# x kept by tiles, the placing two units behind its rows of ones, 30 dense units in the lead, results summed by three engines

## What was changed

The turned x lies by tiles in place of by rows, so that the rows and columns that the dense matmuls read are contiguous; a new copy on ScalarE, `order_x`, brings a pair of query tiles back into token order. The matmuls that place results stand two units behind the rows of ones that they read, not one, and after the unit's other matmuls. The lead has 30 dense units in place of 27, six more stand among the slot groups, and 13 in place of 22 follow them. Queries begin four units ahead of the slots. ScalarE takes the second half of every slot group's exit. Of the ten routed tiles VectorE sums five as before; for the other five ScalarE multiplies by the weights and GpSimd adds. Two tiles are summed in two units. The last multiply and add of a tile are done by the engine that summed it.

```diff
-LEAD = 27
-ADDS = 4
+LEAD = 30
+AMONG = (5, 8, 11, 14, 17, 20)
...
     for g in range(GROUPS):
         out.append(("slots", g, 0))
-    return out + dense[LEAD:], len(early)
+        if g in AMONG:
+            out.append(dense[LEAD + AMONG.index(g)])
+    return out + dense[LEAD + len(AMONG):], len(early)
...
+        xq = xn[:, :, :].rearrange("p j d -> p (j d)").bitcast(F16).rearrange("p (b g n) -> p b g n", b=2, g=2 * KC)
...
-        exit_by_act = lambda k, h: h == 1 and UNITS[k][1] % 2 == 1 and len(leaves[k]) > 1
+        exit_by_act = lambda k, h: h == 1
...
-        Q_AT = lambda p: EARLY + LEAD + 3 * p
+        Q_AT = lambda p: EARLY + LEAD - 4 + 3 * p
...
         HOT_AT = lambda i: EARLY + 1 + 2 * i
-        HOT_END = HOT_AT(NR - 1) + 2
+        PLACE_AT = lambda i: HOT_AT(i) + 2
+        HOT_END = PLACE_AT(NR - 1) + 1
...
-        ADD_AT = LAST + 8
-        adds_by = lambda k: max(0, min(NR * K, ADDS * (k - ADD_AT + 1)))
+        ADD_AT = LAST + 6
+        TILE_AT = lambda i: ADD_AT + i // 2 * 2
+        by_pool = lambda i: i % 2 == 1
...
+        steps_of = lambda i, k: range((k - TILE_AT(i)) * K // 2, (k - TILE_AT(i) + 1) * K // 2) if 0 <= k - TILE_AT(i) < 2 else ()
...
+        finish_by_pool = lambda j: j not in ROUTED or by_pool(ROUTED.index(j))
...
-        by_quad = lambda a: a[:, :, :, :].rearrange("p h k (c r jj) -> p h k c r jj", c=NCH, jj=J)
+        by_tiles = xh[:, :, :, :].rearrange("p h k (c jj r) -> p h k c jj r", c=NCH, jj=J)
...
             def load_results(i):
                 if i >= KRING:
-                    pool.wait_ge(yk_used, K * (i - KRING + 1))
+                    wait_added(pool, i - KRING)
...
+            def add_weighed(i):
+                j, own = ROUTED[i], yk[:, i % KRING, :, :]
+                pool.wait_ge(yk_weighed, K * pool_tiles(i + 1))
+                nc.gpsimd.tensor_tensor(own[:, 0:3, :], own[:, 0:3, :], own[:, 3:6, :], ALU.add)
+                pool.drain()
+                nc.gpsimd.tensor_tensor(acc[:, j, :], acc[:, j, :], own[:, 0, :], ALU.add)
+                nc.gpsimd.tensor_tensor(own[:, 1, :], own[:, 1, :], own[:, 2, :], ALU.add)
+                pool.drain()
+                nc.gpsimd.tensor_tensor(acc[:, j, :], acc[:, j, :], own[:, 1, :], ALU.add).then_inc(yk_pool, 1)
...
             for k in range(LAST, END):
-                for i in range(adds_by(k - 1) // K, adds_by(k) // K):
-                    if i + KRING < NR:
-                        load_results(i + KRING)
+                for i in range(NR):
+                    if k == TILE_AT(i) + 1 and by_pool(i):
+                        add_weighed(i)
+                for i in range(KRING, NR):
+                    if k == TILE_AT(i - KRING) + 1:
+                        load_results(i)
                 for j in FINISH:
-                    if max(finish_at[j] + 1, LAST) == k:
+                    if max(finish_at[j] + 1, LAST) == k and finish_by_pool(j):
                         finish(j)
...
-                    own = by_quad(xh)[:, :, :, c, :, 2 * (i % 2):2 * (i % 2) + 2].rearrange("p h k r t -> p t (h k) r")
+                    own = xh[:, :, :, 2 * i * P:(2 * i + 2) * P].rearrange("p h k (t r) -> p t (h k) r", t=2)
                     nc.scalar.activation(own, turned(i % 2), ACT.Copy).then_inc(xh_ready, 1)
+            def order_x(p):
+                if p >= 2:
+                    act.wait_ge(q_ready, p - 1)
+                c, part = divmod(p, 2)
+                own = by_tiles[:, :, :, c, :, part * P // 2:(part + 1) * P // 2].rearrange("p h k jj r -> p (h k) r jj")
+                nc.scalar.activation(xq[:, p % 2, :, :].rearrange("p g (r jj) -> p g r jj", jj=J), own, ACT.Copy)\
+                  .then_inc(xq_ready, 1)
...
+            def weigh_result(i, k):
+                if k == 0:
+                    act.wait_ge(yk_landed[i % KRING], 16 * (i // KRING + 1))
+                    act.wait_ge(wk_ready, i // 2 + 1)
+                nc.scalar.activation(yk[:, i % KRING, k, :], yk[:, i % KRING, k, :], ACT.Copy, scale=wk[:, i, k:k + 1])\
+                  .then_inc(yk_weighed, 1)
             def silu_sum(j):
                 f = FINISH.index(j)
                 if j in ROUTED:
-                    act.wait_ge(yk_used, K * (ROUTED.index(j) + 1))
+                    wait_added(act, ROUTED.index(j))
...
                 if f >= 2:
-                    act.wait_ge(rows_ready, f - 1)
+                    wait_rows(act, f - 2)
...
-                        hcols = slice(n * w + q, (n + 1) * w, DENSE[c])
+                        hcols = slice(n * w + q * P, n * w + (q + 1) * P)
...
-                place([i for i in range(NR) if HOT_AT(i) + 1 == k])
...
                 for i in leaving(k):
                     for h in range(i != LAST, len(leaves[i])):
                         second_slots(i, h)
+                place([i for i in range(NR) if PLACE_AT(i) == k])
...
-                for n in range(adds_by(k - 1), adds_by(k)):
-                    add(n)
+                if k == ADD_AT:
+                    dve.wait_ge(shared_out, len(shared_no))
+                for i in range(NR):
+                    if not by_pool(i):
+                        for n in steps_of(i, k):
+                            add(i, n)
+                for j in finishing(k - 1):
+                    if not finish_by_pool(j):
+                        finish(j)
```

More of the change, by code:

```diff
@@ L303, in build @@
         wqlo_ready = sem("wqlo_ready")
+        xq_ready = sem("xq_ready")
         q_ready = sem("q_ready")
@@ L311, in build @@
         sm_ready = sem("sm_ready")
-        yk_used = sem("yk_used")
+        yk_weighed = sem("yk_weighed")
+        yk_dve = sem("yk_dve")
+        yk_pool = sem("yk_pool")
+        wk_ready = sem("wk_ready")
         tz_ready = sem("tz_ready")
-        rows_ready = sem("rows_ready")
+        rows_dve = sem("rows_dve")
+        rows_pool = sem("rows_pool")
         UNITS, EARLY = units()
@@ L368, in build @@
         LAST = unit_at[("slots", GROUPS - 1, 0)]
-        ADD_AT = LAST + 8
-        adds_by = lambda k: max(0, min(NR * K, ADDS * (k - ADD_AT + 1)))
+        ADD_AT = LAST + 6
+        TILE_AT = lambda i: ADD_AT + i // 2 * 2
+        by_pool = lambda i: i % 2 == 1
+        dve_tiles = lambda i: sum(not by_pool(n) for n in range(i))
+        pool_tiles = lambda i: sum(by_pool(n) for n in range(i))
+        steps_of = lambda i, k: range((k - TILE_AT(i)) * K // 2, (k - TILE_AT(i) + 1) * K // 2) if 0 <= k - TILE_AT(i) < 2 else ()
         def sums_at(j):
@@ L375, in sums_at @@
             if j in ROUTED:
-                whole = ADD_AT + (K * (ROUTED.index(j) + 1) + ADDS - 1) // ADDS
+                whole = TILE_AT(ROUTED.index(j)) + 2
             else:
                 whole = last_of[j // J] + 4
-            return max(whole, SM_AT(pair) + 1)
+            return max(whole, SM_AT(pair) + 1, LAST + 2)
         FINISH = sorted(range(NT), key=sums_at)
@@ L387, in build, with wait_rows, wait_added @@
         AGAIN = sorted(range(NCH), key=lambda c: min(finish_at[j] for j in range(c * J, (c + 1) * J)))
+        finish_by_pool = lambda j: j not in ROUTED or by_pool(ROUTED.index(j))
+        pool_rows = lambda f: sum(finish_by_pool(j) for j in FINISH[:f])
+        def wait_rows(engine, f):
+            if finish_by_pool(FINISH[f]):
+                engine.wait_ge(rows_pool, pool_rows(f + 1))
+            else:
+                engine.wait_ge(rows_dve, f + 1 - pool_rows(f + 1))
+        def wait_added(engine, i):
+            if by_pool(i):
+                engine.wait_ge(yk_pool, pool_tiles(i + 1))
+            else:
+                engine.wait_ge(yk_dve, dve_tiles(i + 1))
         block = ctx.enter_context(nc.Block())
         pairs_at = lambda k, at: [p for p in range(PAIRS) if at(p) == k]
-        by_quad = lambda a: a[:, :, :, :].rearrange("p h k (c r jj) -> p h k c r jj", c=NCH, jj=J)
+        by_tiles = xh[:, :, :, :].rearrange("p h k (c jj r) -> p h k c jj r", c=NCH, jj=J)
         x_chunk = lambda a, c: a[c * J:(c + 1) * J].rearrange("n p d -> (n p) d").rearrange("(r jj) d -> r jj d", jj=J)
@@ L486, in store_out @@
             def store_out(f):
-                sp.wait_ge(rows_ready, f + 1)
+                wait_rows(sp, f)
                 sp.dma_start(x_tile(out, FINISH[f]), xb[:, FINISH[f], :]).then_inc(out_stored[f % J], 16)
@@ L638, in finish @@
                 pool.wait_ge(x_again[j // J], 16)
-                nc.gpsimd.tensor_tensor(xb[:, j, :], acc[:, j, :], xb[:, j, :], ALU.add).then_inc(rows_ready, 1)
+                nc.gpsimd.tensor_tensor(xb[:, j, :], acc[:, j, :], xb[:, j, :], ALU.add).then_inc(rows_pool, 1)
             pool.wait_ge(xlo_ready, NT)
@@ L713, in copy_gates @@
                     act.wait_ge(gt_stored, 16 * b)
-                nc.scalar.activation(gt[:, 0:n * P].rearrange("e (r j) -> e j r", j=n),
-                                     flat_g[0:E, 0:n * P].rearrange("e (j r) -> e j r", j=n), ACT.Copy)\
-                  .then_inc(gt_ready, 1)
```

(38 more changed lines are left out.)

## The computation

```python
xn = _layernorm(x, axis=-1)
# branch 1: queries, rotation of the first 64 features, relu, tanh, group norm
Q = jax.nn.relu(rope_rotate(xn @ W_Q))
H = jnp.tanh(Q + hh_b)
s = swapaxes(group_norm_rows(H)).reshape(B, T, C)
# branch 2: 32 experts, 6 for each token, and a shared expert
idx, w = _route(xn, Wr, br)              # top 4 of 8 groups, then top 6 experts
for (w1, w2, g) in experts:              # W1 128x256, W2 256x128
    acc += g[:, None] * (jnp.square(jax.nn.relu(xn @ w1.T)) @ w2.T)
shared = jnp.square(jax.nn.relu(xn @ Ws1.T)) @ Ws2.T
out = x + s * silu(shared + acc)
```

## Baseline

| what | value |
|---|---|
| median of 3 runs | 413.05 us (412.12 to 415.01) |
| profiled execution: its time, its span | 411.67 us, 409.9 us |
| TensorE matmuls busy | 293.1 us (72%) |
| VectorE busy | 270.6 us (66%) |
| GpSimd busy | 231.6 us (57%) |
| ScalarE busy | 204.7 us (50%) |
| granted TensorE clock, mean | 0.892 |
| chain that ended last: GpSimd's share, the result scatter's | 22%, 19% |

### One profiled run, no edit

How to read it: one execution, slowest core, us unless ns; L and a number is a source line. 1 busy time by engine, 2 the same in 40 slices (tenths; PEclk the granted TensorE clock), 3 DMA queues, 4 the chain that set the end, 5 groups by cost and what they waited for, 6 DMA issues and landing times.

```text
span 409.9 us, 7342 instructions
## 1 busy us (share of the span) xinstructions
PE 293.1 (72%) x2352; PEld 213.4 (52%) x2352; DVE 270.6 (66%) x666; ACT 204.7 (50%) x334; POOL 231.6 (57%) x249
## 2 busy tenths in 40 slices
PE   0565497756668886997999997886469749449651
PEld 0343364434445554666967885664238637338531
DVE  4685489666666656652588977875468188668681
ACT  5988799644432323342655763654145252442241
POOL 5944767777777760000377777777777301531355
PEclk9996698888888989898999999999869959688988
DMA  8999836777444552149999999843349663566511
GB/s 313 348 423 425 342 98 214 242 235 244 151 138 149 164 170 82 52 113 221 203 232 218 239 231 246 198 131 108 130 136 326 234 240 121 159 167 202 167 52 51
DMA packets 73894, 81.08 MB, mean 198 GB/s; under 512 B 51938, under 2 KB 58370, under 8 KB 73858
## 3 DMA queue, kind: packets, MB, share of 16 engines
q1 hardware_dynamic: 65170, 52.95, 45.5%
q0 software_dynamic: 8688, 27.67, 19.4%
HBM read 34.75 MB, written 33.91 MB: 168 GB/s over the span
## 4 chain that ended last, share of the span: by engine, by line
POOL 22%; issue 18%; PE 8%; DMA 5%; DVE 4%; POOLq 2%; ACT 1%; DVEq 1%; ACTq 0%; SPq 0%
POOL ytab L621 19%; DMA ytab<-wst,place_of 3%; POOL xgt L639 2%; POOLq L637 2%; DMA xgt<-xtab 1%; PE dp L1013 1%; DMA wst<-ytab 1%; PE dp L1015 1%; PE dp L1016 1%; PE hp L959 1%; POOL xs L636 1%; PE hp L957 1%; PE hp L958 1%; DVE xgt L1310 1%; DVE wst L1286 1%
## 5 line engine op out<-in xcount | busy, mean ns | idle before, releaser
L621 POOL DMA_INDIRECT ytab<-wst,place_of x91 | 91.9, 1010 | 75.9 <-DVE wst L1286 49.0
L727 ACT ACTIVATE hf<-hf 128x512 f32<-128x512 f32 (+1 forms) x80 | 49.8, 622 | 97.0 <-DVE hf L1269 93.6
L612 POOL DMA_INDIRECT xtab<-xn,slot x60 | 66.5, 1108 | 19.3 <-issue 19.3
L1013 PE MATMUL dp<-wt,hhi 128*128 128x256 f16 x204 | 60.1, 294 | 9.0 <-DVE hlo L1276 8.9
L1276 DVE SCALAR_TENSOR_TENSOR hlo<-hf,hhi 128x512 f16<-128x512 f32 x74 | 54.5, 736 | 15.4 <-ACT hhi L732 15.3
L1269 DVE SCALAR_TENSOR_TENSOR hf<-hp,gate_bc 128x512 f32<-128x512 f32 x48 | 33.1, 691 | 45.2 <-PE hp L959 42.5
L1015 PE MATMUL dp<-wt,hlo 128*128 128x256 f16 x204 | 59.5, 292 | 0.0
L1016 PE MATMUL dp<-wt,hhi 128*128 128x256 f16 x204 | 59.0, 289 | 0.0
L957 PE MATMUL hp<-xh,wt 128*128 128x512 f16 (+1 forms) x148 | 56.1, 379 | 1.5 <-DVE hf L1269 1.5
L959 PE MATMUL hp<-xh,wt 128*128 128x512 f16 (+1 forms) x148 | 56.5, 382 | 0.0
L958 PE MATMUL hp<-xh,wt 128*128 128x512 f16 (+1 forms) x148 | 56.1, 379 | 0.0
(11 more groups left out here) (180 smaller groups left out, 646.2 us busy)
## 6 DMA issues: line engine op xcount, KB each, us to landing
gate_bc<-gtab SPq DMA_DIRECT2D x48, 256.0 KB, 3.7
xtab<-xgt SPq DMA_DIRECT2D x13, 896.0 KB, 21.9
wst<-in_wts SPq DMA_DIRECT2D x17, 512.0 KB, 6.0
wst<-ytab POOLq DMA_DIRECT2D x10, 768.0 KB, 6.1
xs<-in_x SPq DMA_DIRECT2D x4, 512.0 KB, 4.4
xgt<-in_x SPq DMA_DIRECT2D x4, 512.0 KB, 6.5
out<-xgt SPq DMA_DIRECT2D x16, 128.0 KB, 1.9
ytab<-wst,place_of POOLq DMA_INDIRECT x91
```

Of the source, the lines that this page charges most:

```text
L612: nc.gpsimd.indirect_dma_start(xtab, bass.IndirectOffsetOnAxis(slot[:, i, k:k + 1], 0), xn16[:, ROUTED[i], :, :].rearrange("p h d -> p (h ...
L621: nc.gpsimd.indirect_dma_start(ytab, bass.IndirectOffsetOnAxis(place_of[:, a:a + 1], 0), ysb[:, v % YRING, q, :], None).then_inc(y_stored[ ...
L727: nc.scalar.activation(hf[:, k % HP, 0:width(k)], hf[:, k % HP, 0:width(k)], ACT.Square, scale=W_SCALE ** (-0.5 if gated else -1.0))
L1013: nc.tensor.matmul(o, hhi[:, k % HRING, hcols], hi, start=(e == 0 and q % 2 == 0), stop=False, skip_group_check=True)
```

## Measured

The kernel after takes 379.78 us (median of 9 runs, 378.51 to 381.74) against 412.95 us (10 runs) of the kernel before: the ratio is 0.92, with a 95% interval of 0.9175 to 0.9225. The profiled execution took 381.54 us, its span is 379.6 us. That is inside the range and 8 us above the predicted 372.

What follows compares the result with a forecast made beforehand. Three serial stretches bound the kernel: dense units before the slots, GpSimd's 118 us scatter, and the tail. First add at about 316 us plus 54 us of tail gave a 370 us span, 372 us as timed; range 354 to 392 us.

Steps and rivals of the forecast that it cites:

- The prediction's first step: Before the slots: placing two units later removes most of TensorE's 26 us wait for rows; scatter starts some 15 us earlier.
- three more units: Dense units before the slots: three more leading units give back about 3 us each.
- the copied x and the unstrided rows: Turned x and its reading: the copied x and the unstrided rows move little; no size given.
- The middle step: GpSimd's result scatter: its 118 us stay, with 3 us allowed for six dense units between the slots.
- the forecast's way to a slower kernel: VectorE limits lead (9 us), slot units starve scatter (10 us), tail stays 81 us: about 430 us; slower by over 1%: 0.04.
- the long tail: Part of the slower case: GpSimd's longer queue keeps the tail at 81 us.
- The tail: From first weighted add to end: ten tiles take 48 us, last sums and stores 6, in place of 81.
- a ring of three tiles: Result loads in the tail: with weighing, the ring turns about every 15 us, so ten tiles take 48 us.
- VectorE's add at 0.48 us: Tail: VectorE did 60 adds at 0.48 us each and does 30 after the change.
- GpSimd's price: Tail: GpSimd's half of the adds costs six times 0.74 us for a tile.

## Review

### Why the prediction was right in its sum and wrong in its parts

The main cause of the measured 33 us is the placing, the matmuls that work out where results go, two units behind the rows of ones that they read and behind the unit's other matmuls (the two were moved together). With that move alone the kernel before fell from 413.9 to 390.7 us; with it alone taken back, the kernel after rose from 379.8 to 412.0 us, as slow as the kernel before (ratio 0.9985). The rest is the new layout of x: undone alone, it costs 10.7 us. The two make 23.2 + 10.7 = 33.9 us, against 33.2 measured. The 30 leading units, the six units among the slots and the sums on three engines leave about nothing between them: the kernel after with the old layout took 390.5 us, the kernel before with the placing moved 390.7. They were not run one by one.

The prediction's first step, that the wait for the rows goes, was right in its mechanism: TensorE waited 26.2 us for VectorE's rows before and 1.7 us after. Its size was wrong. It took the 26 us less 9 us for three more units and let the result scatter start some 15 us earlier; it starts 31.5 us earlier (169.3 in place of 200.8 us). Three things were missing. The stops also held the clock down: the same matmuls of the lead were busy for 99.8 us at a granted clock of 0.89 with the placing put back, and for 86.0 us at 0.98 without. The three leading units cost nothing: with the placing moved alone TensorE stood idle for 17.5 us at the first matmul on routed rows, until GpSimd had scattered these rows into the first table, and that matmul starts at 164.1 us with 27 units and, the layout undone, with 30. And that scatter itself started 8.8 us earlier.

The last point is a step that the prediction passed over: it said that the copied x and the unstrided rows move little. The eight copies of the turned x on ScalarE, on the front's path, took 2.49 us each when they wrote elements 8 bytes apart and 1.02 us when they wrote them in one piece. Once the placing was out of the way, GpSimd's scatter behind that front set the start of the slots, and the gain came through: with the layout undone the result scatter starts at 176.8 us, 7.5 us later; the other 3 of the 10.7 us no trace places. While the placing still held the lead the copies were worth nothing: with the placing put back the scatter of x ended 10 us earlier than before and the slots began at 187.3 us, as before. Part of the gain was lost again on the way. A step of that scatter took 1223 ns in the kernel after, 1108 before, which is 7 us over its 60 steps; it took 1.20 us too with the placing moved alone and with the layout undone, but 1.09 with the placing put back and with the matmuls reading x at a stride, where the lead went slower. Why is not shown.

The middle step, a result scatter of 118 us with 3 us for the six units among the slots, was right within those 3 us: 118.4 us before, 118.2 after. VectorE did not limit the lead and the units among the slots did not starve the scatter, as the forecast's way to a slower kernel had it; of that only the long tail came.

The tail was the step that failed. From the first weighted add to the end the forecast was 54 us, and 73.6 us were measured (306.0 to 379.6). The way to that add was longer too: it stands 18.5 us behind the start of the last result scatter, 8.8 us before, and the forecast kept some 9. So from the last result scatter to the end nothing was gained at all (90.7 us before, 92.1 after).

Within the 54 us, the forecast let a ring of three tiles turn every 15 us and counted three tiles for each turn (50 us for ten tiles by that rate; it wrote 48). A turn of 11.7 to 14.1 us does pass, but it moves two tiles, since two are summed together and both are loaded again only when both are done; that is five turns, not three and a third. A fourth tile in the ring took 8.9 us off the kernel. The forecast also took VectorE's add at 0.48 us, from three of them; the mean of all was 0.556 us before and 0.851 after. What that cost no run shows.

Ahead of the first add the forecast had no term for a stop: GpSimd issued three loads at 290.2 us, multiplied a row and then stood for 9.9 us in a drain between that product and its sum. ScalarE waited 22.7 us for that row, its silu having two buffers, and with it the dense units, the weighing and the first add stood still. The row of the page before from which the forecast took GpSimd's price shows such stops: its 16 additions take 740 ns each, and the engine is idle for 34.7 us ahead of them with no releaser in the profile. ScalarE's silu waited 32.4 us for such rows before, too. With GpSimd's drains replaced by semaphores the first weighted add came at 295.4 us and GpSimd's last addition 10.2 us earlier, but the drain that closes the program then took 9.1 us in place of 0.8, and 4.3 us were left. ScalarE still waited 13.2 us there, because GpSimd comes to that row only behind its last scatter and its loads.

The fourth tile and the missing drains were not run together. Even if their 8.9 and 4.3 us add up, they explain less than half of the 29 us that the tail took beyond the forecast; the rest stays open.

That 13 units stood behind the slots and not 22 did not shorten the tail, because TensorE does not pace it: from 314 us to 380 TensorE's matmuls are busy for 24.8 us in 66.

So the sum came out 8 us off (372 us forecast, 379.8 measured) by luck: a lead whose gain was forecast 16 us too small and a tail forecast 29 us too short nearly made up for each other.

### What to carry to other kernels

Put a consumer in an in-order queue a step behind its producer's whole round trip; here ten stops, 26 us in all, made the lead 31 us longer, as the granted clock was 0.89 with them and 0.98 without. Once a wait is gone, look for what then ends last (here GpSimd's scatter) before adding work to fill the gap. For a ring that is refilled in groups, count the turns by the group and not by the buffers, and look at what stands in each engine's program between a load that it issues and its next drain.

### What the runs showed of the hardware that was not expected

- ScalarE's 128x1024 fp16 copy out of the accumulators took 2485 ns with its output elements 8 bytes apart, 1018 ns in one piece. TensorE took 632 ns for a 512-column fp16 matmul whose moving columns lay 8 bytes apart, 379 ns in one piece. As stationary columns the same stride cost 113 ns for a weight load in place of 98, and the matmuls beside them still took 273 ns. The Trainium skill's "SBUF — State Buffer" (Specifications (TRN2)) says of the 16-byte lines that at least two hits in each are needed for full bandwidth, which a stride of 8 bytes has, and that each cross to a new line pays a penalty. That two hits are enough, the copy and the matmul here do not bear out, and the measurement decides.
- A drain of GpSimd behind loads that GpSimd had issued itself took 9.9 us behind three loads in the kernel after, 4.6 to 4.8 behind two and 3.2 behind one; behind four, with a ring of four tiles, it took 11.3. In the kernel before it took 4.7 to 5.6 us behind a single load, so their number alone does not set it. Nor does the moving of their data: the one of 9.9 us ended at 302.5 us, and the DMA engines had moved nothing since 298. With the drains left out, the program's closing drain took 9.1 us, nearly six of them with the DMA engines still. What it waits for the traces do not show.
- VectorE's weighted add took 473 ns at the shortest and 2067 at the longest in the kernel after, 851 in the mean, against 556 in the kernel before, where GpSimd did fewer and shorter additions beside it (GpSimd's longest takes 1807 ns). The Trainium skill's "SBUF — State Buffer" (SBUF: two separate sides) says that VectorE with two operands from SBUF and a GpSimd operation that reads SBUF lock one pair of ports for a whole instruction. The spread here agrees with it, as does one add of 2029 ns that started 0.1 us behind GpSimd's addition of 1.81 us at 341.3 us; but no run took it apart.
